# Issuing the store of each tile's normalised rows from ScalarE, not from SyncE, in a gated cross-attention and expert block

**Profiler page.** The page is one execution under the profiler, slowest core; times in us unless marked ns, Lnnn a source line. Parts: engine busy times, 40 slices in busy tenths (PEclk is TensorE's granted clock), DMA queues, the critical chain, the costliest instruction groups (busy, mean ns, idle before and its releaser), DMA issues.

```text
span 691.2 us, 11552 instructions
## 1 busy us (share of the span) xinstructions
PE 655.4 (95%) x3873; PEld 537.3 (78%) x3873; DVE 593.9 (86%) x775; ACT 456.1 (66%) x1140; POOL 532.3 (77%) x498
## 2 busy tenths in 40 slices
PE   7989999989799999989999999989999999999995
PEld 4556566656688888878888888868888899999995
DVE  6999999997999999989999999899999357565762
ACT  6677777773777777867777778757666545444542
POOL 4899999997868888988888889888888626545233
PEclk9899999999999999999999999999999999999998
DMA  4976698552668888776788877767887878999972
GB/s 133 307 252 215 227 300 271 199 198 78 213 194 264 233 267 237 220 220 181 233 242 249 245 242 221 215 198 236 232 234 227 273 197 270 281 291 313 313 182 30
DMA packets 95455, 157.79 MB, mean 228 GB/s; under 512 B 8091, under 2 KB 73382, under 8 KB 95398
## 3 DMA queue, kind: packets, MB, share of 16 engines
q1 hardware_dynamic: 82390, 139.63, 60.7%
q0 software_dynamic: 12288, 16.79, 13.1%
q10 hardware_dynamic: 720, 0.66, 0.3%
HBM read 123.48 MB, written 33.55 MB: 227 GB/s over the span
## 4 chain that ended last, share of the span: by engine, by line
PE 60%; DMA 12%; DVE 11%; issue 9%; POOL 4%; ACT 2%; SPq 0%; POOLq 0%; ACTq 0%; DVEq 0%
PE bank L1313 21%; PE bank L1331 19%; DMA out_dram<-ys,ids 7%; DVE prod_v L533 4%; PE bank L1234 4%; DVE co L537 3%; PE bank L1254 3%; PE bank L1187 2%; PE bank L1293 2%; DMA w1in<-w_parts 2%; DVE prod_s L551 2%; PE bank L1342 2%; DMA xg<-xn_scratch,ids 1%; PE bank L1266 1%; POOL prod_p L381 1%
## 5 line engine op out<-in xcount | busy, mean ns | idle before, releaser
L1313 PE MATMUL bank<-xin,w1in 128*128 128x256 f32 x1392 | 185.9, 291 | 5.5 <-issue 3.0
L1313 PEld LDWEIGHTS bank<-xin,w1in 128*128 128x128 f32 x1392 | 175.4, 196 | 7.3 <-issue 6.0
L1331 PE MATMUL bank<-w2s,hT 128*128 128x256 f32 x704 | 161.1, 382 | 0.0
L457 POOL DMA_INDIRECT out_dram<-ys,ids x64 | 102.4, 1600 | 73.2 <-DVE ys L734 49.9
L1331 PEld LDWEIGHTS bank<-w2s,hT 128*128 128x128 f32 x704 | 130.5, 190 | 16.1
L537 DVE TENSOR_REDUCE co<-prod_v 128x208 f32<-128x3328 f32 (+2 forms) x32 | 109.4, 3420 | 1.1
L533 DVE TENSOR_TENSOR prod_v<-bank,Ex 128x3328 f32<-128x3328 f32 (+2 forms) x32 | 109.3, 3414 | 0.1
L954 ACT ACTIVATE hT<-bank 128x512 f32<-128x512 f32 x128 | 76.0, 596 | 47.3 <-PE bank L1313 47.0
L440 POOL DMA_INDIRECT xg<-xn_scratch,ids x64 | 66.8, 1043 | 33.4 <-issue 17.0
L389 POOL TENSOR_TENSOR tree_a<-prod_p 128x512 f32<-128x512 f32 (+3 forms) x64 | 85.0, 1329 | 4.7
L381 POOL TENSOR_TENSOR prod_p<-kvs,q 128x1024 f32<-128x1024 f32 (+3 forms) x28 | 77.9, 2781 | 9.1 <-ACT q L904 7.5
(11 more groups left out here) (176 smaller groups left out, 1214.9 us busy)
## 6 DMA issues: line engine op xcount, KB each, us to landing
w1in<-w_parts SPq DMA_DIRECT2D x112, 512.0 KB, 4.6
w2s<-in_L_ffn_w_dram SPq DMA_DIRECT2D x27, 1024.0 KB, 5.7
w_parts<-w1s SPq DMA_DIRECT2D x32, 512.0 KB, 3.3
w1raw<-in_L_ffn_w_dram SPq DMA_DIRECT2D x32, 256.0 KB, 4.4
w_more<-w_parts SPq DMA_DIRECT2D x12, 512.0 KB, 5.8
out_dram<-x SPq DMA_DIRECT2D x32, 128.0 KB, 4.2
xn_scratch<-xn SPq DMA_DIRECT2D x32, 128.0 KB, 2.6
w1raw<-in_L_ffn_w_dram SPq DMA_DIRECT2D x4, 1024.0 KB, 7.2
```

Source lines behind the costliest of these rows:

```text
L457: pool.indirect_dma_start(out=out_rows[:, :], out_offset=bass.IndirectOffsetOnAxis(ap=ids[:, g % 2, p * E + e:p * E + e + 1], axis=0), in_ ...
L1313: ins = pe.matmul(HB[k % 2][:, D * f:D * (f + 1)], w1q[:, w, c, P * f:P * (f + 1)].bitcast(f32r), xin[:, n % 2, x_, c, :], start=(m == 0), ...
L1331: ins = pe.matmul(YB[:, D * p:D * (p + 1)], hT[:, n % 2, f, cols], w2s[:, n % 2, f, :], start=(f == 0), stop=(f == FC - 1))
```

**Timings so far.**

| what | before |
|---|---|
| median of three runs | 693.37 us (689.89 to 695.35) |
| the profiled execution | 693.32 us, span 691.2 us, granted clock 0.985 |
| busy: PE, DVE, ACT, POOL | 655.4, 593.9, 456.1, 532.3 us |
| chain that ended last | PE 60%, DMA 12%, DVE 11%, issue 9%, POOL 4%, ACT 2% |
| SyncE waiting for xn at the store (L255) | 103.2 us in 29 waits, longest 5.2 us |
| PE waiting at L1187 for the write of x2 (L883) | 8.2 us in 10 waits, longest 1.0 us |

**Task.**

```
def reference(x, ctx, g_xattn, g_ffn, W_kv, b_kv, W_out, b_out, gate_w, w1, w2):
    # x, ctx: (16, 256, 256) float32; 16 heads of 16; 8 experts, hidden 1024
    x = x + tanh(g_xattn) * xattn(layernorm(x), ctx, W_kv, b_kv, W_out, b_out, 16)
    x = x + tanh(g_ffn) * ffn(layernorm(x), gate_w, w1, w2)

xattn: kv = ctx @ W_kv.T + b_kv; for each token a 16 x 16 softmax over heads' keys, times v; @ W_out.T + b_out
ffn:   probs = softmax(x @ gate_w.T); g, m = top_k(probs over the tokens of a batch, k = 64) for each expert
       out[m] += g * (gelu(x[m] @ w1[e]) @ w2[e])
```

**Modification.** The function on SyncE that waits for xn and stores it is taken out, with its three calls. ScalarE waits for its own write of xn and issues the same transfer, to the same place and with the same semaphore, before it goes on to its next instruction.

```
             # SyncE
-            def store_xn(t):
-                sp.wait_ge(xn_ready, t + 1)
-                sp.dma_start(xn_d[t // TG][P * (t % TG):P * (t % TG) + P, :], xn[:, t % 2, :]).then_inc(xn_stored[t % 2], 16)
...
-                if 2 <= s <= NT + 1:
-                    store_xn(s - 2)
...
-            store_xn(NT - 2)
             store_x2(NT - 1)
             load_w1(n1, 2)
-            store_xn(NT - 1)
...
             # ScalarE, make_xn(t)
                 act.activation(xn[:, t % 2, :], x2[:, t % 2, :], ACT.Identity, bias=x2_shift[:, :], scale=rs[:, t % 2, 1:2]).then_inc(xn_ready, 1)
+                act.wait_ge(xn_ready, t + 1)
+                act.dma_start(xn_d[t // TG][P * (t % TG):P * (t % TG) + P, :], xn[:, t % 2, :]).then_inc(xn_stored[t % 2], 16)
```

**Estimate beforehand.** The prediction took VectorE, with TensorE in step, to bound the early passes and TensorE's matmuls the stretch from about 178 to 552 us. Its sum was 693.4 + 3 = 696.5 us, range 691 to 702 us.

**Effect.** Slower: a run takes 0.78% more time than it did.

The kernel became slower: 698.55 us (median of 18 runs, 696.14 to 701.57) against 693.49 us before (18 runs), a ratio of 1.0078 with a 95% interval of 1.0061 to 1.0095, so 4.2 to 6.6 us. The profiled execution took 698.83 us, its span is 696.7 us, 5.5 us more than before.

What follows compares the result with a forecast made beforehand.

Steps and rivals of the forecast that it cites:

- within 1%: Whole kernel: the time stays within 1% of the time before; chance 0.76.
- The way to a gain that the forecast named: VectorE's early passes absorb the shift; w1 loads and stores, freed on SyncE, close small gaps: about 692 us.
- No gain from SyncE's 103.2 us of waiting: SyncE's store: its 103.2 us wait for xn delays no w1 load that TensorE waits for; no gain counted.
- The later chain as almost only TensorE's matmuls, without a gap: From about 178 us to 552 us: the chain that ended last is almost only TensorE's matmuls, without a gap.
- A shift of 0.45 to 0.6 us for each issue: ScalarE, each tile: losing 0.10 us of overlap plus the issue shifts the next instruction by 0.45 to 0.6 us.
- A margin of 0.1 to 0.2 us ahead of VectorE: Early passes: 0.1 to 0.2 us of shift absorbed, 0.3 to 0.4 us reaches VectorE in some nine passes: about 3 us.
- The late passes swallow the issue: Late passes: ScalarE's 0.67 us idle, waiting for TensorE, takes in the shift; nothing is lost.
- may add 1 us: Passes around the first routing and two later routing passes, where ScalarE is denser: may add 1 us.

**Why the forecast of a small loss was right, and where it was too small.**

The forecast was 696.5 us, 3 us over the time before; measured were 698.55 us, 5.06 us over. The range of 691 to 702 us held, and so did "within 1%", the likeliest case (0.78%). The way to a gain that the forecast named, to 692 us by transfers no longer held behind the store, did not come.

**The main cause.** In the early passes, those of the first tiles, ScalarE stops for its own write of xn and then issues the store, and both together delay its next instruction, the copy to x2, by 0.56 us. TensorE waits for that copy before it transposes the next context tile, and VectorE then waits for the kv projection, TensorE's matmuls for keys and values: VectorE fell 3.50 us behind over seven tiles. With only the early eight stores on ScalarE the kernel took 696.34 us, 0.62% (0.37 to 0.86%) over the kernel before; with all stores left on SyncE, and ScalarE held as long at the same place by a scratch copy (0.59 us), it took 696.15 us, 0.61% over; with all stores on ScalarE and nine of them issued some instructions later it took 692.39 us, a ratio of 0.9999.

**No gain from SyncE's 103.2 us of waiting: right.** SyncE now waits 272.9 us instead of 174.8 us at its loads of w1, and with nine stores issued later, so that none holds up an instruction that others wait for, the time is that of before (0.9999). The loads wait for TensorE to be done with their buffers, and the trace before shows no wait of TensorE for them. The Trainium skill's page "DMA: Bandwidth & Descriptors" says, in "Issuing engines are not separate DMA queues", that transfers started by ScalarE, SyncE or GpSimd run on the same 16 DMA engines and that a second issuer saves only the time of issuing. By that rule the store itself should not land sooner, and the trace agrees: its median to landing was 2.6 us from SyncE and 2.5 us from ScalarE.

**The later chain as almost only TensorE's matmuls, without a gap: not so at two places.** At each of the two later routings the chain runs through the write of xn, its store and GpSimd's indirect transfers up to the gather of the experts' tokens (in the kernel before from 293.36 to 306.51 us and from 438.65 to 453.00 us), so there the store itself is waited for. The move made it no earlier. The first of the two in the chain that ended last (start us, us, what), before and after:

```profile
293.36 0.61 ACT xn L913
293.99 2.01 DMA xn_scratch<-xn
```

```profile
299.61 0.61 ACT xn L905
300.24 2.08 DMA xn_scratch<-xn
```

Either engine starts the store 0.63 us after the write of xn starts, and it lands about 2 us later.

**A shift of 0.45 to 0.6 us for each issue: right.** It was 0.56 us, of which 0.33 us is the issue; the rest is the lost overlap with the write of xn and the gaps at both ends of the issue. The issue costs this because it waits for the write just ahead of it. Put some instructions later, behind the write of q, it ran beside that write, and the next instruction started 0.51 us after q, as it does without an issue (0.50 us).

**A margin of 0.1 to 0.2 us ahead of VectorE, and so 0.3 to 0.4 us in nine passes: mis-sized.** It was 0.5 us in seven: from VectorE's write of con (a tile's finished attention output) of tile 6 to that of tile 7 it was 121.84 - 108.58 = 13.26 us, against 118.85 - 106.08 = 12.77 us before. So only 0.56 - 0.49 = 0.07 us of the shift was taken up. The pair of times behind the estimate, the end of the kv projection and the start of VectorE's next product, 0.11 us apart, gave the lower end of the margin; the upper end had no row behind it. The two errors, too large a margin and too many passes, nearly cancel: 3 us forecast, 3.50 us seen. That this term came so close is luck.

**The late passes swallow the issue: right but for one.** ScalarE's 0.67 us of idle time ahead of its copy of the transposed xn took up the shift. In pass 11, the first with an expert's matmuls, there is none: the store stands ahead of the copy of k and v, q, a table load and the gelu that TensorE waits for, and the wait went from 2.42 to 3.00 us, 0.58 us. The forecast had set "may add 1 us" beside the sum for the passes around the routing, and left it out of the sum. With the eight early stores put later and pass 11's in place the kernel stood at a ratio of 1.0021, with pass 11's put later too at 0.9999; the intervals overlap (0.9998 to 1.0044, 0.9978 to 1.0020), so the times do not size this place. By the traces VectorE fell 0.41 us behind there in the kernel after. In the two traces of kernels with this store in place and the early passes undisturbed it was 1.6 us, as TensorE's granted clock stood at 0.50 behind the longer wait.

**What stays open.** The two places make 3.50 us and 0.41 to 0.58 us, 3.9 to 4.1 us; the measured ratio stands for 4.2 to 6.6 us. The single runs point to the granted clock for the rest. Its mean was 0.984 in the 18 runs of the kernel after (span 694.0 us at 0.990, 699.4 us at 0.978) and 0.988 in 43 runs of the kernel before that were timed later, not all on one chip. At 0.985 the kernel before had spans of 690.5 to 691.9 us in eight runs, the kernel after 695.3 us in its one. Two parallel lines through all these spans over their clocks lie 4.2 us apart (3.6 to 4.7), an estimate that agrees with the two places.

Why the clock was lower is not shown. In the profiled execution after the change the score sums of pass 9 took 5.36 us instead of 3.74 us, at a mean granted clock of 0.68. The same drop stood in the run with only the late tiles on ScalarE, whose early passes were undisturbed, and was missing in the run with only the early tiles on ScalarE, which had all the delays. With only the late tiles moved the mean clock of ten runs was 0.984 as well, against 0.988 in 24 runs of the kernel before on the same chip. So it may come with the late stores, but no run shows with which, or how.

**What to carry to other kernels.**

An issue that a compute engine makes right behind its own write is paid by the next instruction, here 0.56 us, although ScalarE was only 66% busy: look at who waits for that instruction in every kind of pass, first and last ones too. Place the issue behind a later instruction, when the write that it waits for is long done; here it then ran beside that instruction and delayed nothing, with no idle time needed. SyncE's 103.2 us of waiting were worth nothing, as the trace shows no wait of TensorE for the loads behind the store. Where two engines run in step, a margin is the smallest pair of times around the loop, and 0.07 to 0.1 us was next to none.

**What the runs showed of the hardware.**

The issue on ScalarE took 326 to 336 ns in 32 stores. Right behind the write of xn it started 0.03 us after the end of that write, and the next instruction started 0.10 us after its own end (116.69, 116.72, 117.05 and 117.15 us in one early pass). Put behind the write of q (the queries of a later tile) instead, it started within 0.01 us of the start of that write and ran beside it (both at 116.32 us in one pass), and the next instruction started at 116.83 us, while the write of q lasted to 116.92 us.

TensorE's granted clock fell to the lower of its two levels (0.50, which is 1.2 GHz) for a few microseconds at places that differ from trace to trace of almost the same work. The score sums of pass 9 show that the idle times just ahead do not tell which it will be. After 0.43, 0.47 and 0.72 us of them they ran at 1.00 in the kernel before, and at 0.50 for most of the stretch with only the late tiles on ScalarE. After 0.21, 0.84 and 0.72 us they ran at 0.50 from 146.6 to 149.6 us in the kernel after, and at 1.00 with only the early tiles on ScalarE. Two spans of single executions can therefore differ by more than a microsecond for such a stretch alone (5.36 against 3.74 us), and landmarks along the trace tell which part belongs to the change.
